# Attention and channel-mix layer on eight cores: the order of the first projections, weight loads, row sums and conv stores changed

**Profiler page.** How to read it: one execution, slowest core, us unless ns; L and a number is a source line. 1 busy time by engine, 2 the same in 40 slices (tenths; PEclk the granted TensorE clock), 3 DMA queues, 4 the chain that set the end, 5 groups by cost and what they waited for, 6 DMA issues and landing times.

```text
span 1109.0 us, 24782 instructions; the slowest of 8 cores (1095.3 to 1109.0 us)
## 1 busy us (share of the span) xinstructions
PE 1034.9 (93%) x7696; PEld 588.7 (53%) x7696; DVE 809.5 (73%) x1777; ACT 708.6 (64%) x1140; POOL 85.9 (8%) x119
## 2 busy tenths in 40 slices
PE   2789999999999998879999999999999999999996
PEld 1345555445455554445555555556566566556653
DVE  2746786959696958668688687687787787687664
ACT  5457777677777654635756656657667667657651
POOL 2002122020212011000000000000000000000000
PEclk9899999999999999889999999999999999999998
DMA  8999999756855399953734835645745745845430
GB/s 180 177 193 201 203 167 239 123 149 119 167 147 125 101 171 203 267 154 102 166 126 146 213 119 164 184 139 179 215 143 174 219 144 173 218 131 185 144 106 39
DMA packets 83868, 180.54 MB, mean 163 GB/s; under 512 B 7840, under 2 KB 30368, under 8 KB 83744
## 3 DMA queue, kind: packets, MB, share of 16 engines
q1 hardware_dynamic: 57712, 105.49, 33.7%
q0 software_dynamic: 26032, 73.47, 31.3%
HBM read 134.84 MB, written 58.79 MB: 175 GB/s over the span
## 4 chain that ended last, share of the span: by engine, by line
PE 76%; DMA 13%; DVE 4%; issue 3%; ACT 2%; SPq 1%; POOL 0%; DVEq 0%; ACTq 0%; POOLq 0%
PE PS L636 35%; PE PS L516 23%; PE PS L580 6%; DMA b_XS<-xn_sp 5%; DMA a_wpk<-wqkv 4%; PE PS L562 3%; PE PS L557 3%; DMA b_vf<-v_sp 2%; PE PS L471 1%; PE PS L489 1%; PE PS L480 1%; PE PS L591 1%; PE PS L497 1%; PE PS L600 1%; DMA cv_sp<-a_cv 1%
## 5 line engine op out<-in xcount | busy, mean ns | idle before, releaser
L778 ACT ACTIVATE b_e<-PS,s_con 128x512 bf16<-128x512 f32 (+1 forms) x368 | 220.6, 632 | 113.8 <-PE PS L562 106.0
L516 PE MATMUL PS<-a_xf,a_wpk 128*128 128x512 bf16 x512 | 121.1, 391 | 12.9 <-DMA a_wpk<-wqkv 10.8
L636 PE MATMUL PS<-b_wo,b_hf 128*128 128x512 bf16 x512 | 124.1, 387 | 6.8 <-DVE b_r L1117 5.4
L636 PE MATMUL PS<-s_wv,b_ka 128*128 128x512 bf16 x512 | 120.7, 379 | 3.4 <-DVE b_r L1117 3.0
L636 PE MATMUL PS<-s_wr,b_xr 128*128 128x512 bf16 x512 | 121.6, 381 | 0.8 <-ACT b_r L800 0.4
L636 PE MATMUL PS<-b_xk,s_wk 128*128 128x512 bf16 x512 | 119.9, 379 | 0.2
L516 PE MATMUL PS<-a_xf,a_wpv 128*128 128x512 bf16 x512 | 117.2, 383 | 2.9 <-DMA a_wpv<-wqkv 1.5
L890 DVE TENSOR_TENSOR a_cv<-a_cv,a_tmp 128x2048 bf16<-128x2048 bf16 x96 | 117.0, 1219 | 3.1 <-DVE a_cv L890 3.1
L516 PE MATMUL PS<-a_xf,a_wpq 128*128 128x512 bf16 x512 | 117.9, 381 | 0.0
L868 DVE TENSOR_SCALAR a_tmp<-a_vh,s_cw 128x512 bf16<-128x512 bf16 x384 | 110.2, 354 | 6.1
L516 PEld LDWEIGHTS PS<-a_xf,a_wpk 128*128 128x128 bf16 x512 | 49.9, 100 | 70.4 <-issue 20.6
(11 more groups left out here) (101 smaller groups left out, 1777.8 us busy)
## 6 DMA issues: line engine op xcount, KB each, us to landing
b_x<-x SPq DMA_DIRECT2D x32, 512.0 KB, 7.3
y<-b_x POOLq DMA_DIRECT2D x32, 512.0 KB, 2.9
b_vf<-v_sp SPq DMA_DIRECT2D x40, 258.0 KB, 6.2
a_x<-x SPq DMA_DIRECT2D x20, 512.0 KB, 10.5
b_kf<-k_sp SPq DMA_DIRECT2D x40, 256.0 KB, 5.3
v_sp<-a_vt POOLq DMA_DIRECT2D x8, 1032.0 KB, 10.3
b_vn<-v_sp SPq DMA_DIRECT2D x32, 258.0 KB, 4.8
xn_sp<-a_xf POOLq DMA_DIRECT2D x8, 1024.0 KB, 19.2
```

Source lines behind the costliest of these rows:

```text
L516: last = e.matmul(bank(n % 3), wp[:, kc, 128 * m:128 * (m + 1)], a_xf[st % 2][:, kc, :], start=(kc == 0), stop=(kc == 7), skip_group_check ...
L636: last = e.matmul(bank(n % 3), lhs, rhs, start=(kc == 0), stop=(kc == 7), skip_group_check=True)
L778: e.activation(dst, src, AF.Exp, bias=s_con[:, 0:1], scale=SCL).then_inc(SM["ac_e"], 1)
```

**Old kernel.**

- time, median of 3 runs: 1106.58 us (1106.08 to 1110.12)
- time of the profiled execution: 1110.51 us
- its span, slowest core (core 3): 1109.0 us
- the eight cores' spans: 1095.3 to 1109.0 us
- TensorE (PE) busy: 1034.9 us, 93%
- VectorE (DVE) busy: 809.5 us, 73%
- ScalarE (ACT) busy: 708.6 us, 64%
- GpSimd (POOL) busy: 85.9 us, 8%
- chain that ended last: PE 76%, DMA 13%, DVE 4%, issue 3%
- DMA on that chain: b_XS<-xn_sp 5%, a_wpk<-wqkv 4%

**Task.**

```python
def ripple(x, Wqkv, Wo, conv_w):              # heads H = 8, D = 128, s = 4096
    q, k, v = split(x @ Wqkv, 3)
    tele = attention of each position over offsets 0, 1, 2, 4, ... 4096   # softmax over 14 keys
    conv = depthwise causal convolution of v, 7 taps
    fq, fk = elu(q) + 1, elu(k) + 1
    low  = fq @ (fk^T @ v) / (fq . sum(fk) + 1e-6)
    return (tele + conv + low) @ Wo

def ffn(x, W_r, W_k, W_v, mu_r, mu_k):
    xr, xk = mixes of x and x shifted by one position
    return sigmoid(xr @ W_r^T) * (square(relu(xk @ W_k^T)) @ W_v^T)

xn = layernorm(x)
y  = x + xn + ripple(xn) + ffn(xn)            # x: 8 x 4096 x 1024
```

**Patch.** The groups run in a new order: values of supertile 0, values of supertile 1, keys and queries of 0, keys and queries of 1, then every later supertile as before. The rows of supertile 1 are transposed right behind the values of 0. The weights of values come in halves, asked for after tile 1 of x and not after tile 2; the weights of keys and of queries come whole, the keys' behind the first two reciprocal roots on GpSimd, the queries' behind four. Tiles 4 to 7 of x wait until the first half of the value weights is there. For tiles 0 to 3 the row sums are made on VectorE; the squares stay on ScalarE. The store of the convolution's first half moves from GpSimd's to SyncE's queue. VectorE's order in the first two supertiles follows: the convolution of supertile 1's first half comes ahead of the first `fk`.

```diff
+def group_order():
+    seq = [(0, g) for g in range(8)] + [(1, g) for g in range(8)]
+    seq += [(st, g) for st in (0, 1) for g in range(8, 24)]
+    seq += [(st, g) for st in range(2, NST) for g in range(24)]
+    return seq
...
+    def keep_cv(e, st, q):
+        e.wait_ge(SM["dv_conv"], 2 * st + q + 1)
+        e.dma_start(out=cv_sp[4 * st:4 * st + 4].rearrange("t p c -> p t c")[:, :, 512 * q:512 * q + 512],
+                    in_=a_cv[:, :, 4 * q:4 * q + 4, :].rearrange("p t h c -> p t (h c)")).then_inc(
+            SM[("d_scva", "d_scvb")[q]], 16)
...
     def sync_prog(e):
...
-        for r in range(1, 5):
+        for r in range(1, 4):
             load_x(r)
         e.dma_start(out=s_cw[:], in_=cw_d).then_inc(SM["d_cw"], 16)
-        for r in range(5, 8):
+        e.wait_ge(SM["d_wv0"], 16)
+        for r in range(4, 8):
             load_x(r)
...
         for r in range(8, NT):
             load_x(r)
+            if r == 12:
+                keep_cv(e, 0, 0)
+                keep_cv(e, 1, 0)
+            elif r >= 19 and r % 4 == 3:
+                keep_cv(e, (r - 11) // 4, 0)
+        keep_cv(e, NST - 2, 0)
         e.wait_ge(SM["d_z"], 16)
         load_X(e, 0)
+        keep_cv(e, NST - 1, 0)
...
     def pool_prog(e):
-        e.wait_ge(SM["d_x2"], 16)
-        ... six halves of the weights, values, keys, queries
+        e.wait_ge(SM["d_x1"], 16)
+        e.dma_start(out=a_wpv[:, :, 0:512], in_=wq3[:, :, 2048:2560]).then_inc(SM["d_wv0"], 16)
+        e.dma_start(out=a_wpv[:, :, 512:1024], in_=wq3[:, :, 2560:3072]).then_inc(SM["d_wv1"], 16)
+        rstd(0)
+        rstd(1)
+        halo(0)
+        e.dma_start(out=a_wpk[:], in_=wq3[:, :, 1024:2048]).then_inc(SM["d_wk"], 16)
+        rstd(2)
+        rstd(3)
+        e.dma_start(out=a_wpq[:], in_=wq3[:, :, 0:1024]).then_inc(SM["d_wq"], 16)
+        halo(1)
+        keep_xn(0)
+        keep_xn(1)
+        keep_v(0)
+        keep_cv(e, 0, 1)
+        keep_k(0)
+        keep_q(0)
+        rstd(4)
+        rstd(5)
...
     def tensor_prog(e):
+        for n, (st, g) in enumerate(SEQ):
+            if g == 0:
+                e.wait_ge(SM["ac_t"], t_xn(st, 3) + 1)
+            if st == 0 and g in (0, 4, 8, 16):
+                e.wait_ge(SM[{0: "d_wv0", 4: "d_wv1", 8: "d_wk", 16: "d_wq"}[g]], 16)
...
+            if st == 0 and g == 7:
+                for j in range(4):
+                    xn_tiles(1, j)
...
     def scalar_prog(e):
         def sums(r):
...
+            if r < 4:
+                e.activation(a_junk[:, 0, :], x_slot(r), AF.Square, accum_out=s_sq[:, r:r + 1]).then_inc(SM["ac_sum"], 1)
+                return
...
+            if st == 0 and g == 3:
+                for r in range(4, 8):
+                    sums(r)
+            if st == 0 and g == 7:
+                for j in range(4):
+                    xn_out(1, j)
...
     def vector_prog(e):
+        def row_sums(n):
+            for r in (2 * n, 2 * n + 1):
+                e.wait_ge(SM["d_x%d" % r], 16)
+                summed[n] = own(e.tensor_reduce(s_sum[:, r:r + 1], x_slot(r), mybir.AxisListType.X, ALU.add))
...
+        row_sums(0)
         stats(0)
+        row_sums(1)
+        stats(1)
         norm(0)
-        stats(1)
         norm(1)
         e.wait_ge(SM["d_cw"], 16)
-        for st in range(NST):
+        conv(0, 0, 0, 4)
+        stats(2)
+        stats(3)
+        norm(2)
+        norm(3)
+        conv(0, 0, 4, 7)
+        e.wait_ge(SM["dv_conv"], 1)
+        conv(0, 1, 0, 7)
+        e.wait_ge(SM["dv_conv"], 2)
+        conv(1, 0, 0, 7)
+        fk(0)
+        e.wait_ge(SM["dv_fk"], 1)
+        stats(4)
+        norm(4)
+        stats(5)
+        norm(5)
+        e.wait_ge(SM["dv_conv"], 3)
+        conv(1, 1, 0, 7)
+        for st in range(2, NST):
```

More of the change, by code:

```diff
@@ L235, in x_slot @@
         return a_x[:, r % 5, :] if r % 5 < 3 else a_xl[:, r % 5 - 3, :]
-    names = ["d_con", "d_id", "d_cw", "d_c", "d_z", "d_wv0", "d_wv1", "d_wk0", "d_wk1", "d_wq0", "d_wq1", "d_ffn", "d_wv2", "d_wo",
+    names = ["d_con", "d_id", "d_cw", "d_c", "d_z", "d_wv0", "d_wv1", "d_wk", "d_wq", "d_ffn", "d_wv2", "d_wo",
              "d_x0", "d_x1", "d_x2", "d_x3", "d_x4",
@@ L251, in build_nc @@
     UNIT = score_units()
+    SEQ = group_order()
+    GROUP = {sg: n + 1 for n, sg in enumerate(SEQ)}
     def t_xn(st, j):
-        return j if st == 0 else 12 * st - 4 + j
+        return 4 * st + j if st < 2 else 12 * st - 4 + j
     def t_v(st, j):
-        return 12 * st + 4 + j
+        return 8 + j if st == 0 else 12 * st + 4 + j
     def t_fk(st, j):
@@ L388, in rstd, with keep_xn @@
                             ALU.pow).then_inc(SM["po_rstd"], 1)
-        rstd(0)
-        rstd(1)
-        for st in range(NST):
-            par = st % 2
+        def keep_xn(st):
             e.wait_ge(SM["ac_t"], t_xn(st, 3) + 1)
@@ L396, in pool_prog, with halo @@
                 e.wait_ge(SM["d_sxn"], 16 * st)
-            e.dma_start(out=xn_sp[:, :, 512 * st + 2:512 * st + 514], in_=a_xf[par][:]).then_inc(SM["d_sxn"], 16)
+            e.dma_start(out=xn_sp[:, :, 512 * st + 2:512 * st + 514], in_=a_xf[st % 2][:]).then_inc(SM["d_sxn"], 16)
+        def halo(st):
+            par = st % 2
             if st == 0:
                 e.memset(a_vh[0][:, :, 0:8], 0.0).then_inc(SM["po_halo"], 1)
[L400 to L404, removed]
@@ L405, in pool_prog @@
-            if st > 0:
[L406 to L413, removed]
+                return
@@ new lines, in halo, with keep_v @@
+            if st >= 2:
+                e.wait_ge(SM["dv_conv"], 2 * (st - 1))
+            e.wait_ge(SM["ac_a"], GROUP[st - 1, 7])
+            e.tensor_copy(a_vh[par][:, :, 0:8], a_vh[1 - par][:, :, 512:520]).then_inc(SM["po_halo"], 1)
+        def keep_v(st):
+            e.wait_ge(SM["ac_t"], t_v(st, 3) + 1)
+            if st > 0:
+                e.wait_ge(SM["d_sv"], 16 * st)
+            e.dma_start(out=v_sp[4 * st:4 * st + 4].rearrange("t p c -> p t c"),
+                        in_=a_vt[:].rearrange("p t h c -> p t (h c)")).then_inc(SM["d_sv"], 16)
@@ new lines, in keep_k, with keep_q @@
+        def keep_k(st):
+            e.wait_ge(SM["ac_a"], GROUP[st, 15])
+            if st > 0:
+                e.wait_ge(SM["d_sk"], 16 * st)
+            e.dma_start(out=k_sp[4 * st:4 * st + 4].rearrange("t p c -> p t c"),
+                        in_=a_k[:].rearrange("p t h c -> p t (h c)")).then_inc(SM["d_sk"], 16)
+        def keep_q(st):
+            e.wait_ge(SM["ac_a"], GROUP[st, 23])
+            if st > 0:
+                e.wait_ge(SM["d_sq"], 16 * st)
+            e.dma_start(out=q_sp[4 * st:4 * st + 4].rearrange("t p c -> p t c"),
+                        in_=a_q[:].rearrange("p t h c -> p t (h c)")).then_inc(SM["d_sq"], 16)
@@ L414, in pool_prog @@
+        keep_xn(0)
[6 more added lines that the diff above has]
+        rstd(5)
+        for st in range(1, NST):
+            if st > 1:
+                keep_xn(st)
+                halo(st)
+                e.wait_ge(SM["d_scvb"], 16 * (st - 1))
+                keep_cv(e, st - 1, 1)
+                if st + 1 < NST:
+                    rstd(2 * st + 2)
+                    rstd(2 * st + 3)
             if st in (1, 2, NST - 1):
@@ L424, in pool_prog @@
             if st == NST - 1:
-                e.wait_ge(SM["pe_a"], 24 * st + 8)
+                e.wait_ge(SM["pe_a"], GROUP[st, 7])
                 e.dma_start(out=b_wo[:], in_=wo_d.rearrange("(k p) m -> p k m", p=128)).then_inc(SM["d_wo"], 16)
[L427 to L448, removed]
+            keep_v(st)
+            keep_k(st)
+            keep_q(st)
         e.wait_ge(SM["d_scvb"], 16 * (NST - 1))
-        e.dma_start(out=cv_sp[4 * NST - 4:4 * NST].rearrange("t p c -> p t c")[:, :, 512:1024],
-                    in_=a_cv[:, :, 4:8, :].rearrange("p t h c -> p t (h c)")).then_inc(SM["d_scvb"], 16)
+        keep_cv(e, NST - 1, 1)
         e.wait_ge(SM["dv_fk"], NST)
@@ L476, in v_tiles @@
             n = t_v(st, j)
-            e.wait_ge(SM["ac_a"], 24 * st + 8)
+            e.wait_ge(SM["ac_a"], GROUP[st, 7])
             e.wait_ge(SM["ac_t"], n - 1)
@@ L504, in tensor_prog @@
             xn_tiles(0, j)
[L505 to L528, removed]
@@ new lines, in tensor_prog @@
+        for n, (st, g) in enumerate(SEQ):
[3 more added lines that the diff above has]
+                e.wait_ge(SM[{0: "d_wv0", 4: "d_wv1", 8: "d_wk", 16: "d_wq"}[g]], 16)
+            if n >= 3:
+                e.wait_ge(SM["ac_a"], n - 2)
+            m, wp = g % 8, (a_wpv, a_wpk, a_wpq)[g // 8]
+            for kc in range(8):
+                last = e.matmul(bank(n % 3), wp[:, kc, 128 * m:128 * (m + 1)], a_xf[st % 2][:, kc, :],
+                                start=(kc == 0), stop=(kc == 7), skip_group_check=True)
+            last.then_inc(SM["pe_a"], 1)
+            if st == 0 and g == 7:
+                for j in range(4):
+                    xn_tiles(1, j)
+            if st > 1 and 4 <= g < 8:
+                fk_tiles(st - 1, g - 4)
```

(90 more changed lines are left out.)

**Predicted.** The first phase was taken as bound by weight loads until about 74 us, then by TensorE. Starting the seventeenth group 9.5 us sooner, less about 1 us for the key store, gave 1098 us, range 1091 to 1105.

**After the run.** New time over old: 1.005, so close to no change.

The changed kernel took 1115.47 us (median of 14 runs), the kernel before 1109.73 us beside it (14 runs). The ratio is 1.005, 95% interval 1.0029 to 1.007: slower by half a per cent, where 1098 us and a gain were forecast. Every ratio here is estimated from the fast executions alone (in some executions the cores of one die show a lower granted clock and take some per cent longer), so it need not be the quotient of the two medians beside it.

A forecast was written before the change was run, and what follows sets the result against it.

The forecast's parts named there:

- the start: First phase: sixteen value groups run ahead of the keys; the seventeenth group starts near 64 us instead of 73.45, 9.5 us won.
- the key weights: Loads at the start: the whole key weights land at 62 to 65 us, the bytes ahead of them staying nearly the same.
- The query weights: Loads at the start: they land at about 76 us, before they are needed near 80.
- VectorE's backlog should be gone by the third supertile: VectorE in the first supertiles: work it is behind with is caught up by the third supertile; no size given.
- the rest moves with TensorE: Everything after the start, the passage into the second phase too, shifts with TensorE; no separate size given.
- the rival: Late x tiles 4 to 7 hold ScalarE, key and convolution stores stall the next supertile: 1109 us; chance of slower 0.07.
- The key store: GpSimd's queue: two stores of normalised rows precede it, it must land before ScalarE overwrites keys near 98; about 1 us off.

**Why the prediction was wrong.**

**The main cause.** The change was forecast to gain 8.6 us and lost about 5.5 (ratio 1.005 of 1109.73 us). The new order puts the first half of supertile 1's convolution ahead of the first `fk` (elu(k) + 1 for supertile 0's keys, which TensorE transposes) on VectorE. The first halves of all supertiles share one buffer, in `a_cv`, and that of supertile 0 was still on its way to memory: 512 KB, issued at 52.7 us, 29.45 us to landing, while query weights, tiles of x and normalised rows were under way as well (the DMA engines' busy share was 1.02 from 50 to 74 us). VectorE waited 14.1 us, `fk` came at 102.9 us, and TensorE waited 13.8 us for it. With `fk` alone put ahead of that convolution the kernel took 1097.42 us against 1104.68 for the kernel before, ratio 0.995: a per cent faster than the change as it is, with the store still at 23.8 to 29.0 us. With the key store ahead and the tiles of x not held back as well the ratio was 0.9916, about 9.3 us of 1109.73: the forecast gain was there, behind this wait.

**Right in direction, and in size on the slowest core: the start.** The forecast said that sixteen groups of values take the place of the waits for the key weights, and that the seventeenth group starts near 64 us instead of 73.45, 9.5 us won. On the slowest core it started at 64.94. Over the eight cores it started at 63.5 to 69.1 us, median 67.2 against 73.3 before: 6.2 us won. TensorE began at 21.07 us on the slowest core, forecast near 22. The query weights were there at 78.4 us, forecast about 76, and in time for their first group at 80.5.

**Wrong in its ground: the key weights.** They were said to land at 62 to 65 us and to set that start. They landed at 51.7 us (48.6 to 54.5 over the cores), and no group waited for them. The forecast took the bytes ahead of them as nearly the same; it did not weigh that the query weights behind them were now asked for at 44.4 us instead of 15.6, nor that four tiles of x were held back. What set the start was ScalarE: it takes the row sums of tiles 4 to 7 between two evictions, the last of these tiles landed at 39.5 us, and TensorE stood 6.3 us for the eviction. With these tiles not held back, and nothing else changed, the seventeenth group started at 64.7 us in the median instead of 67.2. That the slowest core came out near the forecast is luck: the chain through x ended there at nearly the hour that the forecast gave to the weights.

**The step that failed: "VectorE's backlog should be gone by the third supertile", and the rest moves with TensorE.** The backlog was compared with the third supertile. The wait for the store of `a_cv` is in no term of the sum (only the rival names a stall by that store), and the consumer that mattered came sooner: the transposes of `a_fk` behind the fifth query group, at 89.3 us. From the slowest core before to the slowest after, the sum is: 8.5 us won by the seventeenth group, 13.8 us of waiting, and about 2.1 us for work at a lower granted clock behind it, together 7.4 us lost. In the median of the cores 6.2 us were won by the seventeenth group, and the third supertile's values started 7.5 us later (145.9 instead of 138.3 us); the wait was 8.1 to 14.1 us.

**What a wait costs beside itself.** Behind the 6.3 us wait for the eviction TensorE's granted clock was 0.50, and eight matmuls took 3.57 us; in full work, at a granted clock of 1.00, eight took 1.89 us. The Trainium skill, "TensorE: Matmul & The Clock Gate", section "What's actually happening", gives the engine two clocks, 1.2 GHz after idleness and 2.4 GHz in steady work. The trace agrees with these two levels.

**The rival named in the forecast.** It gave 1109 us if late tiles of x held ScalarE and the key store and the convolution's store then stalled the next supertile; a slower outcome had a chance of 0.07. ScalarE was held and the convolution's store did stall the work; their weight was misjudged. Freeing the tiles of x alone left the ratio at 1.0028, because the wait for `a_fk` grew to 15.8 us on the slowest core. The key store, for which about 1 us was taken off, did no harm in the changed kernel; once `fk` was put first it held TensorE up to 2.4 us, and with the convolution's store issued behind tile 8 of x instead, 9.4 us on one core.

**The stores' queue.** That the first convolution store moved to SyncE's queue is not the cause: with this store alone back on GpSimd's queue it took 29.5 us again on the slowest core, and the ratio was 1.0066. The Trainium skill, "DMA: Bandwidth & Descriptors", section "Issuing engines are not separate DMA queues", says that DMAs started by different engines share the same 16 DMA engines and interleave there; the trace agrees so far as the store took 25.4 to 29.7 us from one engine's queue and 26.4 to 30.6 from the other's.

**What stays open.** Why this store takes 29 us is only partly shown: with four tiles of x issued behind it instead of ahead of it, it landed in 14.0 to 19.4 us on five cores, and in 27.1 to 29.5 on three, and what sets these cores apart was not found. Of the 7.5 us lost by the third supertile, 5.5 arrive at the end; by the last supertile of the first phase the gap was 4.7 us (386.8 to 391.4 us, medians of the cores), and where the rest went was not tried. The single parts for the start (row sums on VectorE, one tile earlier, whole weights) were not tried one by one either.

**What to carry to other kernels.**

When stages are reordered, check for each engine in order not only that its work fits, but what each piece waits for: a buffer whose store runs while weights are being loaded can be free late (here 25.4 to 29.7 us after the store was issued), and everything behind that piece on the same engine waits too. Put what another engine needs soonest (here `fk`, 5 us of work) ahead of what waits for a store. And price a store or load from rows of the stretch in which it will run; when one wait is removed, the next one, until then hidden behind it, can take part of the gain (here the key store, 2.4 us in one kernel and 9.4 us on one core of another).

**What the runs showed that was not expected.**

- The store of a first convolution half, 512 KB each time, takes 3.0 us at its quickest in the changed kernel (core 6, SyncE's eight stores) and 29.4 us for the first, issued at 52.7 us; issued on GpSimd's queue, with nothing else changed, the first took 29.5 us on the slowest core.
- Within one run of one kernel, with the store issued behind tile 8 of x, the landing was 14.0 us on one core and 29.5 us on another.
- The key weights as one load were there at 51.7 us, against 14.7 + 49.3 = 64.0 us for the second of two halves before, with the value weights ahead of them in both. Holding back tiles 4 to 7 of x is the smaller part: in the median of the cores the key weights were whole at 63.3 us before, at 52.5 us after, and at 55.5 us with these tiles not held back. The rest was not tried part by part: one load instead of two, and the query weights, asked for at 15.6 us before, right behind the keys', and at 44.4 us after.
